# A decoder of twelve sublayers on eight cores: value products of the 8-wide heads in 32-column tiles, four heads at once, and masked second-pass banks first written by TensorE with 256 columns of zeros

### What is the reference?

```python
x = x + L0_attn(ln(x))          # 16 heads of 8, causal, ALiBi
x = x + L0_xattn(ln(x), ctx)    # 16 heads of 8 on 77 context rows, relu(s + bias)**2 in place of exp
x = x + L0_ffn(ln(x))           # 15 routed experts and a shared one
x = x + L1_attn(ln(x))          # 16 heads of 8, full, output scaled per head
x = x + L1_xattn(ctx, ln(x))    # 16 heads of 64, own keys and context
x = x + L1_ffn(ln(x))
x = x + L2_attn(ln(x))          # 16 heads of 8 twice: causal, then a local window of 32
x = x + L2_xattn(ctx, ln(x))    # 8 heads of 64
x = x + L2_ffn(ln(x))
x = x + L3_attn(ln(x))          # 16 heads of 64, causal
x = x + L3_xattn(ctx, ctx, ln(x), mask)   # 16 heads of 8 on the context
x = x + L3_ffn(ln(x))           # 8 experts, 2 of them per token

# one attention, x of (4, 512, 128), all float32
scores = einsum('bhqd,bhkd->bhqk', q, k) * scale
attn = softmax(where(mask, scores, -inf))
out = einsum('bhqk,bhkd->bhqd', attn, v)
return concat_heads(out) @ Wo
```

### What does the change do?

In thin attentions the value operand of a head is now 32 columns wide. The products of four heads for one key tile are issued one after the other, each with its output in its own 32 partitions of the PSUM bank, so that each head has a strip of the bank with 8 values and 8 sums. Two banks hold 16 heads, and at the end ScalarE copies both to SBUF and four products of 128 columns for each query tile move sums and values to their places ahead of the division; Wo has its rows reordered to suit. The exponentials of thin attentions have 12 buffers in place of 4, and a new list of steps alternates pairs of heads of two groups. In causal and local attentions each bank of the second pass is first written with a placeholder product of 256 columns of zeros.

The negated maximum is now copied into a row of its own, one of a pair by ScalarE and the other by VectorE, in place of two additions on 32 partitions by VectorE. In L0_xattn the mask goes in through the identity as a large negative number, in place of a multiplication on VectorE. The zeros and ones of the value operand are written in the first block and in two feed-forward sublayers, not in each attention. The row of ones in wide attentions is written by GpSimd in place of ScalarE.

```diff
--- before.py
+++ after.py
@@ -30,7 +30,7 @@
 COPIES = 3
-MAX_ROW, BY_KEY, BY_QUERY, MASKED = 24, 25, 27, 29
+MAX_ROW, BY_KEY, BY_QUERY, MASKED = 0, 25, 27, 29
...
+    return np.asarray(w).reshape(16, 8, -1)[QUADED].reshape(128, -1)
+def moves():
+    p = Pack()
+    strip, half = np.arange(128) // 32 * 32, np.arange(128) % 16
+    for name, source in (("sums", strip + 16 + half), ("values", strip + half)):
+        for g in range(2):
+            m = np.zeros((128, 128), np.float32)
+            to = np.arange(128)[np.arange(128) % 32 // 16 == g]
+            m[source[to], to] = 1
+            p.add(f"{name}_{g}", m)
+    return p
 def swap_pairs(w):
...
+    def thin_heads(self, t, g, offset, rows=128):
+        at = (CTX_V if t == 4 else t * THIN_V) + g * 256 + offset
+        v = self.v[0:rows, at:at + 2 * 136].rearrange("p (b r) -> p b r", r=136)[:, :, 0:128]
+        return v.rearrange("p b (i c) -> p b i c", c=32)[:, :, :, 0:8]
+    def move(self, name):
...
         if wide:
             self.units = [(h,) for h in range(heads)]
         else:
-            self.units = [tuple(range(h, h + 4)) for h in range(0, heads, 4)] if relu else \
-                [(0,), (1,)] + [(h, h + 1) for h in range(2, heads, 2)]
+            self.units = [(h, h + 1) for h in range(0, heads, 2)]
         self.unit_of = {h: u for u, unit in enumerate(self.units) for h in unit}
         self.per_group = 1 if wide else 8
...
         return chunk * self.kw + at
     def v_cols(self, pos, tile):
+        if not self.wide:
+            at = (CTX_V if tile == "ctx" else tile * THIN_V) + pos * 32
+            return slice(at, at + 32)
...
     def bank(self, job):
         return self.sub.core.ps[:, OUT_BANK if job in self.late else self.ring(job) % 6, :]
+    def plan_quads(self):
+        tiles, pairs = self.step_tiles, len(self.units)
+        skew = len(tiles) // 2
+        slots = []
+        for at in range(pairs // 2 * len(tiles) + skew):
+            slot = []
+            for odd in range(2):
+                q, i = divmod(at - odd * skew, len(tiles))
+                if 0 <= q < pairs // 2:
+                    slot += [(p, tiles[i]) for p in self.units[2 * q + odd]]
+            slots.append(slot)
+        scores = [] if self.relu else [(p, t) for p in range(self.heads) for t in self.score_steps]
+        per_unit = 2 * len(self.score_steps)
+        total = self.heads * len(tiles)
+        lead = per_unit * 3 // 2 if skew else per_unit * 3
+        late = [(4 * c - 4 if self.relu else (4 * c - (2, 1)[side == "k"]) * per_unit // 2, (kind, side, c))
+                for kind, side, c in self.late]
+        ev, done, guards, count, waiting = [], 0, 0, 0, []
+        def score(upto):
+            nonlocal done, guards
+            while done < min(upto, len(scores)):
+                project(done)
+                ev.append(("score",) + scores[done])
+                if count == 0:
+                    ev.append(("warm",))
+                done += 1
+                if done > (guards + 1) * per_unit or done == len(scores):
+                    guard()
+        def project(at):
+            while late and late[0][0] <= at:
+                ev.append(late.pop(0)[1])
+        def guard():
+            nonlocal guards
+            if not self.relu and guards < pairs and (guards + 1) * per_unit <= done:
+                ev.append(("guard", guards))
+                guards += 1
+        score(per_unit)
+        if self.value_scale:
+            ev.append(("ka", "out"))
+        score(lead)
+        for slot in slots:
+            for i, (p, t) in enumerate(slot):
+                while not self.relu and guards <= self.unit_of[p]:
+                    score(done + 1)
+                    guard()
+                ev.append(("expo", p, t))
+                if self.relu:
+                    project(count)
+                count += 1
+                score(lead + min(per_unit // 2, count // 2) + count * len(scores) // total)
+                if i == 1:
+                    while waiting:
+                        ev.append(waiting.pop(0))
+            for q in {p // 4 for p, t in slot if p % 4 == 3}:
+                t = [t for p, t in slot if p == 4 * q + 3][0]
+                waiting.append(("value", q, t))
+                if t == tiles[-1] and q % 2:
+                    waiting.append(("lift", q // 2))
+        assert not late and guards == (0 if self.relu else pairs) and done == len(scores)
+        ev += waiting
+        for i in range(self.tiles):
+            ev += [("move", i), ("divide", 0, i)]
+        return ev
     def plan(self):
...
         if kt == "ctx" or self.pattern == "full":
-            return 0, self.nq, None
+            return 0, self.nq, self.sub.core.masked_keys[:, :] if self.relu else None
         if self.pattern == "causal":
...
+    def probs(self, n):
+        co = self.sub.core
+        if self.wide or n % 12 < 4:
+            return co.p[:, n % (4 if self.wide else 12), :]
+        at = MORE_P + (n % 12 - 4) * N
+        return co.v[:, at:at + N]
+    def probs_free(self, e, n):
+        if self.wide and n >= 4:
+            e.wait_ge(self.sub.s["valued"], n - 3)
+        elif not self.wide and n >= 12:
+            e.wait_ge(self.sub.s["valued"], self.used[self.order[n - 12]])
     def places(self, tiles):
         at, out = 0, []
...
             at += n
         return out
-    def fill(self, e):
+    def fill(self, e, normed):
         co, s = self.sub.core, self.sub.s
-        tiles = len(self.key_tiles)
-        if not self.wide:
-            e.memset(co.q_heads[:, 0:4 * N].bitcast(F32), 0.0).then_inc(s["padded"], 1)
-        if self.wide:
-
-            v = co.v[:, 0:tiles * self.vw].rearrange("p (h two c) -> p h two c", two=2, c=128)
+        if not self.ones and not self.blank:
+            return
+        e.wait_ge(s["normed"], normed)
+        for c in self.blank:
+            co.heads_blank(e, c, self.nq).then_inc(s["padded"], 1)
+        if self.ones:
+            v = co.v[:, 0:self.ones].rearrange("p (h two c) -> p h two c", two=2, c=128)
             e.memset(v[:, :, 0, 64:128], 1.0).then_inc(s["filled"], 1)
-            e.wait_ge(s["filled"], 1)
             e.memset(v[:, :, 1, 0:64], 1.0).then_inc(s["filled"], 1)
-            return
-        if self.relu:
-            e.memset(co.spare[:, 0:N], 0.0)
-        e.memset(co.v[:, 0:tiles * self.vw + 128], 0.0).then_inc(s["filled"], 1)
-        e.wait_ge(s["filled"], 1)
-        for t in range(tiles):
-            for g in range(2):
-                at = t * self.vw + g * 1024
-                ones = co.v[:, at:at + 8 * 136].rearrange("p (h r) -> p h r", r=136)
-                ones = ones[:, :, 64:72] if g == 0 else ones[:, :, 0:8]
-                last = e.memset(ones, 1.0)
-        last.then_inc(s["filled"], 1)
-        for c in range(1, 4):
-            e.memset(co.q_heads[:, 4 * c * N:(4 * c + 4) * N].bitcast(F32), 0.0).then_inc(s["padded"], 1)
+            e.wait_ge(s["filled"], 2)
+            e.memset(co.k_high[64:65, :].bitcast(F32), 1.0).then_inc(s["filled"], 1)
+    def blank_wait(self, e, c):
...
@@ -1301,6 +1427,11 @@
     def guard(self):
         return self.sub.core.guard_wide if self.wide else self.sub.core.guard_thin
+    def guard_row(self, pos):
+        co, r, qc = self.sub.core, STRIP * (pos % 4) + MAX_ROW, self.q_col(pos)
+        return co.q_heads[r:r + 1, qc:qc + self.nq], co.ps[r:r + 1, TURN_BANK, 0:self.nq]
...
@@ -1372,14 +1505,19 @@
                 if n >= 2:
                     e.wait_ge(s["relu" if self.relu else "probs"], n - 1)
+                if self.relu and n == 0:
+                    e.wait_ge(s["keep_ready"], 1)
                 if self.relu and pos % 4 == 0 and pos and tiles == self.step_tiles[0]:
                     self.operand_wait(e, pos // 4)
                 if not self.relu:
-                    e.wait_ge(s["guarded"], u + 1)
-                if self.wide and n == 0:
-
-                    e.wait_ge(s["ones_filled"], 1)
+                    e.wait_ge(s["guarded"], (u + 1) * self.guards)
+                if self.pattern in ("causal", "local"):
+                    co.keep_warm(e, 1, EXPO_BANK + n % 2, 256)
+                if self.ones and n == 0:
+                    e.wait_ge(s["filled"], 3)
                 for t, place in zip(tiles, self.places(tiles)):
                     first, m, mask = self.expo_queries(t)
...
                                         stop=True, skip_group_check=True)
                 last.then_inc(s["expo"], 1)
             elif kind == "value":
...
@@ -1410,17 +1550,50 @@
                     first, m, _ = self.expo_queries(t)
                     keys = self.ctx_rows if t == "ctx" else 128
                     last = e.matmul(ps[:, VALUE_BANK + g % 2, first:first + m], co.v[0:keys, self.v_cols(pos, t)],
...
+        opens = tiles == self.step_tiles[0] and q % 2 == 0
+        closes = tiles == self.step_tiles[-1] and q % 2 == 1
+        e.wait_ge(s["probs"], max(numbers) + 1)
```

(162 more changed lines are left out.)

125 lines of the change are left out of this document (72 added, 53 removed).

### What did one profiled run look like?

How to read it: one execution, slowest core, us unless ns; L and a number is a source line. 1 busy time by engine, 2 the same in 40 slices (tenths; PEclk the granted TensorE clock), 3 DMA queues, 4 the chain that set the end, 5 groups by cost and what they waited for, 6 DMA issues and landing times. The chain is left out here.

```text
span 1212.7 us, 13505 instructions; the slowest of 8 cores (1189.0 to 1212.7 us)
## 1 busy us (share of the span) xinstructions
PE 1043.8 (86%) x4651; PEld 632.6 (52%) x4651; DVE 713.3 (59%) x1445; ACT 511.2 (42%) x1008; POOL 91.0 (8%) x84
## 2 busy tenths in 40 slices
PE   1899887959999889899976899958978998889888
PEld 0466443724555345455642466526934555578557
DVE  4555476576652666777546455376556755587454
ACT  1234353323345556656412233312354654585242
POOL 4100210040000100000022000040000001000300
PEclk9999979867999999999996688878998999899799
DMA  4000100010000000000010000010000002000400
GB/s 107 1 1 1 59 15 27 1 70 1 0 1 0 20 0 1 0 1 1 1 55 1 1 1 1 1 46 1 1 8 0 1 1 100 1 2 1 148 1 5
DMA packets 3356, 20.61 MB, mean 17 GB/s; under 512 B 653, under 2 KB 1114, under 8 KB 2522
## 3 DMA queue, kind: packets, MB, share of 16 engines
q1 hardware_dynamic: 3290, 19.75, 4.9%
HBM read 19.62 MB, written 0.13 MB: 16 GB/s over the span
## 5 line engine op out<-in xcount | busy, mean ns | idle before, releaser
L1412 PE MATMUL ps<-p,v 128*128 128x512 f32 (+6 forms) x944 | 373.1, 492 | 2.5 <-DVE p L1476 2.5
L1537 ACT ACTIVATE p<-ps 128x512 f32<-128x512 f32 (+6 forms) x392 | 198.3, 508 | 346.2 <-PE ps L1396 171.4
L501 PE MATMUL ps<-idle,identity_b 128*128 128x512 bf16 x603 | 181.3, 419 | 13.2 <-PEq L1614 9.2
L1412 PEld LDWEIGHTS ps<-p,v 128*128 128x128 f32 x944 | 164.9, 199 | 38.2 <-DVE p L1476 8.8
L1450 DVE TENSOR_REDUCE guard_thin<-ps 128x1 f32<-128x512 f32 (+4 forms) x256 | 122.4, 496 | 99.9 <-PE ps L1350 71.9
L1393 PE MATMUL ps<-q_heads,k_parts 128*128 128x512 f32 (+4 forms) x288 | 157.6, 561 | 7.7 <-DVE q_heads L1464 6.4
L1486 DVE RECIPROCAL sums<-sums 128x128 f32<-128x128 f32 x86 | 81.5, 948 | 73.8 <-ACT sums L1515 73.0
L1388 PE MATMUL ps<-q_high,k_both 128*128 128x512 f32 (+4 forms) x184 | 109.4, 595 | 2.2 <-DVE q_low L1459 2.1
L1347 PE MATMUL ps<-k_parts,q_heads 128*128 128x512 f32 (+4 forms) x256 | 107.7, 435 | 0.5 <-issue 0.3
L1450 DVE TENSOR_REDUCE guard_wide<-ps 128x1 f32<-128x512 f32 (+1 forms) x128 | 82.2, 655 | 18.5 <-PE ps L1347 12.4
L501 PEld LDWEIGHTS ps<-idle,identity_b 128*128 128x128 bf16 x603 | 54.9, 106 | 71.1 <-issue 47.2
(11 more groups left out here) (321 smaller groups left out, 1518.5 us busy)
## 6 DMA issues: line engine op xcount, KB each, us to landing
v<-in_L_ffn_gate_up SPq DMA_DIRECT2D x1, 2816.0 KB, 16.1
weights_odd<-in_L_ffn SPq DMA_DIRECT2D x1, 2135.0 KB, 10.3
weights_odd<-in_L_attn SPq DMA_DIRECT2D x1, 2113.0 KB, 10.0
weights_odd<-in_L_xattn SPq DMA_DIRECT2D x1, 2050.0 KB, 9.4
weights_odd<-in_L_ffn SPq DMA_DIRECT2D x1, 1540.0 KB, 8.2
weights_odd<-in_L_xattn SPq DMA_DIRECT2D x1, 1359.0 KB, 7.0
weights_even<-in_L_xattn SPq DMA_DIRECT2D x1, 832.5 KB, 5.3
weights_odd<-in_L_attn_g SPq DMA_DIRECT2D x1, 816.5 KB, 5.1
```

The lines of the kernel that those rows point to most:

```text
L501: e.matmul(self.ps[:, bank, :], self.identity_b[:, :], self.idle[:, :], start=True, stop=True, skip_group_check=True)
L1412: last = e.matmul(ps[:, VALUE_BANK + g % 2, first:first + m], co.v[0:keys, self.v_cols(pos, t)], co.p[0:keys, n % 4, place], start=opens a ...
L1537: e.activation(co.p[0:keys, n % 4, 0:m], bank, ACT.Exp, scale=self.scale).then_inc(s["probs"], 1)
```

### How long did it take before?

| | |
|---|---|
| device time, median of 2 runs | 1241.0 us (1226.4 to 1255.6) |
| the profiled execution: its own time | 1214.47 us |
| its span on the slowest core | 1212.7 us |
| spans of the 8 cores | 1189.0 to 1212.7 us |
| granted TensorE clock, mean of each core | 0.912 to 0.940 |
| PE busy | 1043.8 us, 86% |
| PE weight loads busy | 632.6 us, 52% |
| DVE busy | 713.3 us, 59% |
| ACT busy | 511.2 us, 42% |
| POOL busy | 91.0 us, 8% |

### What was expected?

The prediction took TensorE to bound the kernel where the change acts. From 1241 us it took 115 for value products, added 8 for sublayer ends and took 5 for fills and guard copies: 1129 us, range 1085 to 1175 us.

### Did it help?

The kernel now needs 8.8% less time.

| | before | after |
|---|---|---|
| device time, median | 1227.6 us (10 runs, 1197.9 to 1255.6) | 1111.7 us (11 runs, 1099.4 to 1160.6) |
| ratio after to before | | 0.912, 95% interval 0.905 to 0.920 |
| the profiled execution: its own time | 1214.5 us | 1101.9 us |
| spans of the 8 cores | 1189.0 to 1212.7 us | 1081.4 to 1100.1 us |

The kernel is 8.8% faster. The ratio is taken over executions in which no die ran at a lower granted clock than the other; the medians hold all executions.

The account below looks back on a forecast made before the run.

Parts of the forecast that it names:

- fills and guard copies: Earlier fills of the value operand and the guard copies: expected to give some 5 us back.
- the ends of the sublayers: Copies and moves at the end of six attentions: 1 to 2 us each, 8 us together added.
- Overlap of the four tiles: Four 32-column value products cost 1.3 of one old product, removing about 68% of 212.7 us, 144 us.
- What of it reaches the time: Value products in six thin attentions: about 115 us kept as gain, 33 of it in L1_attn.
- VectorE as the floor: In L1_attn, VectorE's 53.16 us less half of the 32-partition additions sets a floor of about 48 us.
- a mixture of waits: In L1_attn, waits keep the stage nearer 68 than 48 us.
- The placeholder products: 160 products of 256 columns, at most 0.19 us each, half hidden in waits, already counted in the stages.
- the clock as a risk: TensorE with more gaps may be granted a lower clock; L2_attn_g had 0.80 with PE nearly always busy.
- The rival: Four tiles run one after the other, nothing removed, about 30 us added, to 1271 us; chance of slower 0.03.

### Why was the prediction right, and which of its steps were wrong?

The prediction was 1129 us from 1241 us, a ratio of 0.910, and 0.912 (0.905 to 0.920) was measured. The total was right by luck: its terms were far off in opposite directions. It took 115 us off for the value products and 5 us for fills and guard copies, and added 8 us for the ends of the sublayers. On core 3 the loops with the value products fell by 48.4 us, the stretches that the fills had held up by 64.7 us, and the ends grew by 18.2 us. (1241 us was the median of two executions of the kernel before; ten gave 1227.6 us.)

**The main cause was not the predicted one.** The larger part of the gain is that GpSimd no longer fills the value and query operands at the start of each thin attention, beside VectorE's normalisation. The prediction gave the fills and the guard copies "some 5 us" and named no row for it. On core 3 the stretches from a thin attention's start to its first score fell by 64.7 us of 104.1 us. Before, four VectorE instructions took 12.6 us beside a memset of 7.06 us and three of 5.33 us together, and 1.1 us after; an instruction of 4 elements a partition took 6.06 us. With one wait added to the kernel before, which starts the fills behind the normalisation and changes nothing else, it took 1145 us beside 1203 us, ratio 0.954 (0.949 to 0.958). With long memsets put back at the start of the thin attentions of the new kernel it took 0.948 (0.937 to 0.959) of the kernel before in place of 0.912, and the six starts grew by 44 us. Both say the same from either side. The step that failed is this term of 5 us: it held no cost for VectorE working beside GpSimd's memsets. GpSimd is busy for only 8% of the span of before, and no wait of core 3 names it; the cost stood in the length of VectorE's instructions, with TensorE waiting behind them. Both could be read before the change. The products that turn the normalised rows had TensorE idle for 60.3 us ahead of them on the slowest core (62.7 us on core 3, 5.3 us after), and the normalising instruction had a mean of 1661 ns where it takes 341 ns after.

**Overlap of the four tiles: right, and better than assumed.** The prediction took a quad at 1.3 times one old product. Four 32-column products of four heads are called a quad here. In L1_attn at a full clock one old product, whose operand is 128 columns wide (two instructions; core 1), spans 1.02 us and a quad (eight instructions; core 3) 1.06 to 1.07 us:

```profile
347.11 1.02 PE L1412 MATMUL ps<-p,v 128*128 128x512 f32 x2
312.69 1.07 PE L1568 MATMUL ps<-v 128*32 128x512 f32 x8
```

So 212.7 us of value products in five stages became 56.8 us, 156 us less in place of the 144 us forecast (150 us less on core 3). The Trainium skill, "TensorE: Matmul & The Clock Gate", section "🎯 Why this matters for your kernels", gives 2.38 times for three such tiles; the two lines above, eight instructions in nearly the time of two, make it 3.8 times for four in this kernel (4 x 1.02 / 1.07).

**What of it reaches the time: wrong by more than half.** The prediction expected 115 us of the value products' time as gain, with VectorE as the floor and a mixture of waits above it (L1_attn at 68 of 101 us). The loops, from first score to last value product, fell by 48.4 us. That sum also holds the new order of steps, the cheaper guard copies and the mask through the identity, which no run takes apart. VectorE was not the floor: in the loop of L1_attn it was busy 53.5 of 100.8 us. A new wait took its place: ScalarE, which had hardly waited for them before, stood for 30.6 us of that loop in waits for value products, since the product now comes once for four heads and a buffer of exponentials is free only after it. With 15 buffers of exponentials in place of 12 and the same order of steps the six loops lost another 39.7 us (L1_attn 100.8 to 84.6 us), and the core took 1051.6 us in place of 1087.3 us; this rests on one execution, whose eight cores agree within 6 us. Of the 115 us, 48 came and 40 more were held back for want of three buffers; for the remaining 27 us no run was made. A part may be the clock: the loop of L0_xattn ran at 0.78 in place of 0.94, that of L3_xattn at 0.64 in place of 0.93.

**The ends of the sublayers: 18 us, not 8.** Two copies, a transfer to its place by TensorE and the division now follow one another. In L1_attn the end grew from 8.1 to 11.7 us, in L3_xattn from 5.0 to 9.7 us.

**The placeholder products: counted as a cost, and they are what keeps the gain.** The prediction priced 160 placeholder products of 256 columns, which write zeros into each masked bank of the second pass, at up to 0.19 us each, and named the clock as a risk, without putting the two together. In the trace they have a mean of 276 ns. Without them the kernel took 0.939 (0.937 to 0.941) of the kernel before in place of 0.912: the granted clock in the loop of L2_attn_g fell from 0.98 to 0.71 and that loop grew from 79.7 to 95.9 us, though it held 64 products fewer.

**The rival.** The strongest way to slower was that the four tiles run one after the other, each as long as an old product, which gave 1271 us. The 1.07 us of a quad refute it.

### What carries over to other kernels?

When a change also removes work of GpSimd, look at the mean of VectorE's SBUF-to-SBUF TENSOR_SCALAR and CAST instructions beside that work: an instruction that should take 0.2 us and takes 6 us is being held. A wait can lead there, as TensorE's 62.7 us for the normalised rows did here, but it names VectorE; that GpSimd stands behind it shows only in the length of the instruction. A long memset beside VectorE belongs behind it; in short pieces with a wait between them it cost 14 us here in place of 44 us. When products of several heads are merged into one step, count how long each of its inputs now stays in its buffer; with too few buffers the engine that writes them starts to wait for TensorE. And when TensorE work is taken out of a loop, read the granted clock of the loop, since a little cheap work may have to come back.

### What did the runs show of the hardware?

- VectorE's TENSOR_SCALAR and CAST between SBUF tiles waited for the end of GpSimd's memset (6.06 us in place of 0.17 us beside one of 7.05 us; a cast 1.84 us in place of 0.22 us beside one of 1.83 us); TENSOR_TENSOR (0.16 us), RECIPROCAL (0.18 us) and TENSOR_REDUCE (0.69 us) did not.
- Whether memsets that follow without a wait hold it for the whole run is open. In the kernel before, the last two normalised tiles of L1_attn came at about 262 us, the end of three memsets that began at 256.64 us; with long memsets put back in the new kernel, a cast came through at the end of the first of three. With a wait between pieces of 128x1024, 15.2 us of memsets left the four instructions at 1.64 us.
- Four 32-column f32 products of 512 columns, two instructions each, took 1.07 us together, where one with 128 columns took 1.02 us.
- Removing 64 placeholder products of 256 columns from the loop of L2_attn_g lowered its granted clock from 0.98 to 0.71 (a mean of the two levels, 1.2 and 2.4 GHz) and made the loop some 16 us longer on six of the eight cores; on the other two it fell to 0.92 and the loop grew by 1 us.
